# Split-half layout of the q and k channels without a swap matmul, and residual and bias folded into the gather of expert rows

### Which function is being tuned?

```python
B, L, D, H, T = 2, 2048, 256, 16, 8          # head width 16
xn = layernorm(x)
q, k, v = heads(xn @ w_qkv + b_qkv)          # (B, H, L, 16) each
# rotation of q and k, per head: the second 8 channels are the partners of the first 8
t1, t2 = t[..., :8], t[..., 8:]
t = concat([t1 * cos - t2 * sin, t1 * sin + t2 * cos])
o = softmax(q @ k.T / 4) @ v
attn = o @ w_out + b_out
expert = argmax(xn @ sign(tile_sigs).T)      # one of 8 per token
ffn = xn @ W[expert] + b[expert]
out = x + attn + ffn                         # float32
```

### What does the change do?

The columns of w_qkv for q and k are permuted on the way in, so that blocks 0 and 1 hold the first and the second halves of all q heads, and blocks 2 and 3 those of k. The rotation partner of a channel is then on the same partition of the neighbouring block. The permutation matmul, its PSUM tiles and its table go. VectorE forms `(qk_ps + bias) * sin` straight from PSUM and later adds it, scaled by plus or minus the channel scale, to the neighbour's cos product. The cos and sin products have four buffers, the steps behind them run two steps later, and the cos and sin tables are kept once and not per batch. Loads of head stacks take 2 x 8 rows instead of 16 adjacent ones.

At slot 29 of stage B x is loaded into the tile that the expert rows will fill, GpSimd adds the output bias in four instructions, and the 32 gathers add to the tile instead of writing it. Stage C then has one addition per tile, no loads of x, eight PSUM tiles; the denominators of the last head are moved from ScalarE's queue, and its normalisation signals each of its four chunks.

```diff
-            sp.dma_start(q_st[to, :], parts_dram[qa, bass.ds(row, DH), b * L:(b + 1) * L]).then_inc(signal, 16)
-            sp.dma_start(k_st[to, :], parts_dram[ka, bass.ds(row + D, DH), b * L:(b + 1) * L]).then_inc(signal, 16)
+            own = slice(b * L, (b + 1) * L)
+            sp.dma_start(q_st[to, :], rows(parts_dram, qa, 0, h, own)).then_inc(signal, 16)
+            sp.dma_start(k_st[to, :], rows(parts_dram, ka, 1, h, own)).then_inc(signal, 16)
...
+def move_den(engine, slot, o_acc, den, o_moved):
+
+    a = slot % 2
+    for c in range(QC):
+        engine.dma_start(den[a][VW * c:VW * (c + 1), :],
                      o_acc[a][VW * c + DH:VW * c + DH + 1, :].rearrange("a (p n) -> a p n", p=VW)).then_inc(o_moved[a], 16)
...
-                act.wait_ge(swap_mm, n + 1)
                 act.wait_ge(qcos_done, n + 1)
 
-                nc.scalar.activation(qk_sb[s % 2][:], qk_ps[s % 2][:], ACT.Identity, bias=bqk[:, m:m + 1],
+                nc.scalar.activation(qk_sb[s % 2][:], qk_ps[m][:], ACT.Identity, bias=bqk[:, m:m + 1],
                                      scale=qk_scale[:, m:m + 1]).then_inc(qk_done, 1)
...
-                if exists(i, s - 2):
-                    hi_part(i, s - 2)
-                if folds(i, s - 3):
-                    fold_hi(i, s - 3)
+                if exists(i, s - 4):
+                    hi_part(i, s - 4)
+                if folds(i, s - 5):
+                    fold_hi(i, s - 5)
...
-                pool.wait_ge(roped_done, n + 1)
-
-                pool.sem_inc(qk_seen, 1)
-                nc.gpsimd.tensor_tensor(qcos[s % 2][:], qk_sb[s % 2][:], cos_sb[:, bass.ds(G * GROUP, GROUP)],
+                if n >= MB:
+
+                    pool.wait_ge(roped_done, n - MB + 3)
+                nc.gpsimd.tensor_tensor(qcos[s % MB][:], qk_sb[s % 2][:], cos_sb[:, bass.ds(G % GROUPS * GROUP, GROUP)],
                                         ALU.mult).then_inc(qcos_done, 1)
...
+            def sin_product(i, s):
+                n, G, m = i * BODY + s, group(i, s), s % MB
                 if known_group(G, s, 1):
                     dve.wait_ge(more_tables_in, 32)
                 if s == 0 and i == 1:
 
                     dve.wait_ge(late_in, 16 * LATE)
-                dve.wait_ge(swap_mm, n + 3)
-
-                dve.wait_ge(roped_done, n + 1)
-                nc.vector.tensor_tensor(qsin[s % 2][:], sw_ps[s % 2][:], sin_sb[:, bass.ds(G * GROUP, GROUP)],
-                                        ALU.mult).then_inc(qsin_done, 1)
+                dve.wait_ge(qk_done, n + 1)
+                if n >= MB:
+
+                    dve.wait_ge(roped_done, n - MB + 4)
+                nc.vector.scalar_tensor_tensor(qsin[m][:], qk_ps[m][:], bqk_raw[:, m:m + 1], sin_sb[:, bass.ds(G % GROUPS * GROUP, GROUP)],
+                                               ALU.add, ALU.mult).then_inc(qsin_done, 1)
+
+            def rope_sum(i, s):
+                n, m = i * BODY + s, s % MB
+                other, scale = (m + 1, neg_scale) if m % 2 == 0 else (m - 1, qk_scale)
                 dve.wait_ge(qcos_done, n + 3)
-                dve.wait_ge(qsin_done, n + 3)
-
-                if later_step(i, s, 2):
+                dve.wait_ge(qsin_done, n + 3 + (m % 2 == 0))
+
+                if n >= 2:
                     dve.wait_ge(lo_done, n - 1)
-                nc.vector.tensor_tensor(roped[s % 2][:], qcos[s % 2][:], qsin[s % 2][:], ALU.add).then_inc(roped_done, 1)
+                nc.vector.scalar_tensor_tensor(roped[s % 2][:], qsin[other][:], scale[:, m:m + 1], qcos[m][:], ALU.mult,
+                                               ALU.add).then_inc(roped_done, 1)
 
             def step(i, s):
                 if s % MB == 0 and group_exists(i, s + MB):
                     norm(i, s + MB)
                 if exists(i, s - 1):
                     take_v(i, s - 1)
-                    rope_sum(i, s - 1)
+                    sin_product(i, s - 1)
+                if exists(i, s - 3):
+                    rope_sum(i, s - 3)
...
+                if exists(i, s - MB):
+
+                    pe.wait_ge(qk_done, i * BODY + s - MB + 1)
+                    pe.wait_ge(qsin_done, i * BODY + s - MB + 3)
                 for k in range(KD):
-                    last = nc.tensor.matmul(qk_ps[s % 2][:], wqk_sb[:, k, m * P:(m + 1) * P], xt_sb[g][:, k, :],
+                    last = nc.tensor.matmul(qk_ps[m][:], wqk_sb[:, k, m * P:(m + 1) * P], xt_sb[g][:, k, :],
                                             start=(k == 0), stop=(k == KD - 1))
...
-            def swap_halves(i, s):
-                pe.wait_ge(qk_done, i * BODY + s + 1)
-
-                pe.wait_ge(qsin_done, i * BODY + s + 1)
-                nc.tensor.matmul(sw_ps[s % 2][:], swap_sb[:], qk_sb[s % 2][:], start=True, stop=True).then_inc(swap_mm, 1)
...
+                if slot == X_AT:
+                    sp.wait_ge(vh_done, SLOTS)
+                    for g in range(X_PARTS):
+                        sp.dma_start(ffn_sb[:, g * XT:(g + 1) * XT, :], x_tiles[:, g * XT:(g + 1) * XT, :]).then_inc(x_back[g], 16)
...
-            pool.wait_ge(vh_done, SLOTS)
+            for g in range(X_PARTS):
+                own = ffn_sb[:, g * XT:(g + 1) * XT, :]
+                pool.wait_ge(x_back[g], 16)
+                nc.gpsimd.tensor_tensor(own, own, bout_row[:].unsqueeze(1).broadcast_to([P, XT, D]), ALU.add).then_inc(biased_x, 1)
             for c in range(2):
                 pool.wait_ge(y_stored[c], 16 * (1 + NT // 2))
+            pool.wait_ge(biased_x, X_PARTS)
             for n in range(TILES):
-                nc.gpsimd.indirect_dma_start(ffn_sb[:, n, :], None, y_dram,
-                                             bass.IndirectOffsetOnAxis(row_of[:, n:n + 1], 0)).then_inc(back_in, 16)
+                nc.gpsimd.indirect_dma_start(ffn_sb[:, n, :], None, y_dram, bass.IndirectOffsetOnAxis(row_of[:, n:n + 1], 0),
+                                             compute_op=ALU.add).then_inc(back_in, 16)
...
         @block.gpsimd
         def _(pool):
-            for n in range(TILES):
-                if n == TURN:
-                    normalise(pool, nc, LAST // GROUP_HEADS, o_t, rden_t, o_moved, rden_in, normed)
-                pool.wait_ge(x_in[n % TURN], 16 * (n // TURN + 1))
-                nc.gpsimd.tensor_tensor(x_sb[n % TURN][:], x_sb[n % TURN][:], bout_row[:], ALU.add).then_inc(xb_done, 1)
+            normalise(pool, nc, LAST // GROUP_HEADS, o_t, rden_t, o_moved, rden_in, normed)
...
-                if n == KT:
-                    pe.wait_ge(normed, SLOTS // GROUP_HEADS)
+                if b and t % (KT // QC) == 0:
+                    pe.wait_ge(normed, GROUPS_DONE + t // (KT // QC) + 1)
                 if n >= BUFS:
 
-                    pe.wait_ge(sum_done, n - BUFS + 1)
+                    pe.wait_ge(y_done, n - BUFS + 1)
...
-            def add_ffn(n):
+            for n in range(TILES):
+                if n == 3:
+                    take_rden(dve, nc, LAST, LAST % HEAD_BUFS, den, rden, o_moved, rden_done, rden_out)
                 dve.wait_ge(y_mm, n + 1)
                 if n >= BUFS:
 
-                    dve.wait_ge(y_done, n - BUFS + 1)
-                nc.vector.tensor_tensor(part_sum[n % BUFS][:], y_ps[n % BUFS][:, 0:D], ffn_sb[:, n, :],
-                                        ALU.add).then_inc(sum_done, 1)
-
-            def add_x(n):
-                dve.wait_ge(sum_done, n + 1)
-                dve.wait_ge(xb_done, n + 1)
-                if n >= TURN:
-
-                    dve.wait_ge(y_out[n % TURN], 16 * (n // TURN))
-                nc.vector.tensor_tensor(y_sb[n % TURN][:], part_sum[n % BUFS][:], x_sb[n % TURN][:], ALU.add).then_inc(y_done, 1)
-
-            for n in range(TILES + 1):
-                if n == 6:
-                    take_rden(dve, nc, LAST, LAST % HEAD_BUFS, den, rden, o_moved, rden_done, rden_out)
-                if n < TILES:
-                    add_ffn(n)
-                if n:
-                    add_x(n - 1)
+                    dve.wait_ge(y_out[n % BUFS], 16 * (n // BUFS))
+                nc.vector.tensor_tensor(y_sb[n % BUFS][:], y_ps[n % BUFS][:, 0:D], rest_sb[:, n, :], ALU.add).then_inc(y_done, 1)
...
```

More of the change, by code:

```diff
@@ L83, in build_tables @@
     cos, sin = np.cos(angles), np.sin(angles)
-    heads = P // DH
-    rope = np.stack([np.tile(np.concatenate([cos, cos]), (heads, 1)),
-                     np.tile(np.concatenate([-sin, sin]), (heads, 1))]).astype(np.float32)
+    rope = np.stack([np.tile(cos, (H, 1)), np.tile(sin, (H, 1))]).astype(np.float32)
     ident = np.eye(P, dtype=np.float32)
[L89 to L92, removed]
     rank = np.arange(T, 0, -1, dtype=np.float32)[None, :]
@@ L138, in routed_attention_kernel @@
         ident_h = keep("ident_h", [P, P], F16)
-        stage_a(nc, x, w_qkv, b_qkv, w_out, b_out, sigs_t, bqk_cols, rope, ident, swap, rank, dispatch, token_id,
```

(101 more changed lines are left out.)

53 lines of the change are left out of this document (27 added, 26 removed).

### Where does the old version spend its time?

One profiled execution on the slowest core, in us unless ns is written; L12 is line 12 of the kernel. 1 busy time (PEld: TensorE's weight loads), 2 busy tenths in 40 slices (PEclk: granted clock), 3 DMA queues, 4 the chain that ended last, 5 costly groups with the idle time before them and its releaser, 6 DMA issues. The chain is left out here.

```text
span 1551.4 us, 39552 instructions
## 1 busy us (share of the span) xinstructions
PE 1452.7 (94%) x13111; PEld 472.1 (30%) x13111; DVE 1254.9 (81%) x2719; ACT 1270.4 (82%) x1574; POOL 359.3 (23%) x457
## 2 busy tenths in 40 slices
PE   6997999999999899989999899989998999999997
PEld 3553222222222222222222222222222222233225
DVE  5777899798888788878888788878887888888607
ACT  4653179899999899989999799979998999999980
POOL 5986036100110031100110031001100211000707
PEclk9998589899999999999999999989999999999998
DMA  6544201311322122211322132223211123110416
GB/s 219 177 131 153 53 2 38 77 46 46 66 66 49 45 55 55 61 29 52 66 62 50 44 66 66 49 51 65 62 47 33 44 61 62 35 38 17 115 27 208
DMA packets 83528, 104.17 MB, mean 67 GB/s; under 512 B 31301, under 2 KB 65749, under 8 KB 82530
## 3 DMA queue, kind: packets, MB, share of 16 engines
q1 hardware_dynamic: 67104, 66.89, 16.8%
q0 software_dynamic: 10512, 29.44, 7.6%
q10 hardware_dynamic: 5682, 4.95, 1.2%
HBM read 71.93 MB, written 24.42 MB: 62 GB/s over the span
## 5 line engine op out<-in xcount | busy, mean ns | idle before, releaser
L1179 ACT ACTIVATE probs<-st_ps 128x1024 f32<-128x1024 f32 x1024 | 1018.4, 1038 | 29.6 <-PE st_ps L1403 13.4
L1206 DVE TENSOR_REDUCE chunk_max<-wide_ps 128x1 f32<-128x512 f32 x1276 | 847.6, 686 | 182.3 <-PE wide_ps L1389 171.9
L1418 PE MATMUL o_ps<-probs,vh 128*32 128x256 f32 x8192 | 664.7, 397 | 34.8 <-issue 18.2
L1403 PE MATMUL st_ps<-q_st,k_st 51*128 51x512 f16 x2048 | 643.4, 388 | 0.0
L1389 PE MATMUL wide_ps<-k_st,q_st 48*128 48x512 f16 x1276 | 468.3, 396 | 8.2 <-DVE chunk_max L1206 2.3
L1145 ACT ACTIVATE apart_abs<-wide_ps 128x512 f32<-128x512 f32 x384 | 232.7, 606 | 132.8 <-PE wide_ps L1389 108.4
L1389 PE MATMUL wide_ps<-f_st,q_st 48*128 48x512 f16 x768 | 304.7, 398 | 8.8 <-DVE chunk_max L1206 7.0
L1418 PEld LDWEIGHTS o_ps<-probs,vh 128*32 128x32 f32 x8192 | 162.3, 108 | 393.2 <-issue 331.4
L1212 DVE CUSTOM_DVE_ANT_0 fold_sum<-wide_ps,apart_abs 128x512 bf16<-128x512 f32 x384 | 261.6, 681 | 5.5 <-PE wide_ps L1389 3.2
L1389 PEld LDWEIGHTS wide_ps<-k_st,q_st 48*128 48x128 f16 x1276 | 115.6, 93 | 323.5 <-issue 201.3
L1087 POOL COPY vh<-v_sb 128x256 f32<-128x256 f32 x32 | 12.5, 396 | 807.7 <-ACT o_acc L1165 804.4
(11 more groups left out here) (141 smaller groups left out, 762.5 us busy)
## 6 DMA issues: line engine op xcount, KB each, us to landing
q_st<-qk_parts SPq DMA_DIRECT2D x192, 64.0 KB, 2.6
k_st<-qk_parts SPq DMA_DIRECT2D x192, 64.0 KB, 2.6
qk_parts<-parts SPq DMA_DIRECT2D x16, 512.0 KB, 3.0
ffn_sorted<-y_tile SPq DMA_DIRECT2D x40, 128.0 KB, 2.0
xn<-xn_sb SPq DMA_DIRECT2D x8, 512.0 KB, 4.0
o_t<-o_acc SPq DMA_DIRECT2D x128, 32.0 KB
rden_t<-rden SPq DMA_DIRECT2D x32, 128.0 KB, 2.6
out_dram<-y_sb SPq DMA_DIRECT2D x32, 128.0 KB, 2.7
```

Source lines behind the costliest of these rows:

```text
L1179: nc.scalar.activation(probs[kt % P_BUFS][:, half * (L // 2):(half + 1) * (L // 2)], st_ps[half][:], ACT.Exp, scale=scale).then_inc(exp_do ...
L1206: nc.vector.tensor_reduce(maxima[:, qt, j:j + 1], wide_ps[k % WIDE][:], AX_X, ALU.max).then_inc(wide_read, 1)
L1403: mm = nc.tensor.matmul(st_ps[half][:, c * 512:(c + 1) * 512].rearrange("p (c q) -> p c q", c=2), k_st[u][HALF:HALF + RA, kt * P:(kt + 1) ...
L1418: last = nc.tensor.matmul(o_ps[VW * c:VW * (c + 1), half * OQ:(half + 1) * OQ], vh[u][:, kt, :], probs[kt % P_BUFS][:, q:q + OQ], start=(k ...
```

### How long did it take before?

| | us |
|---|---|
| median of 3 runs (lowest, highest) | 1547.37 (1546.26, 1548.03) |
| profiled execution, time / span | 1553.24 / 1551.4 |
| TensorE / VectorE / ScalarE / GpSimd busy in the span | 1452.7 / 1254.9 / 1270.4 / 359.3 |
| GpSimd on the folds of stage A (three lines, 8 + 8 + 8 instructions) | 8.5 + 6.3 + 9.3 |
| first output addition of stage C (VectorE) starts | 1510.2 |
| last output addition of stage C starts, lasts | 1547.87, 0.64 |
| last row of x for stage C asked for at, lands after | 1543.58, 3.40 |
| last gather of expert rows in stage B starts | 1472.1 |

### What was predicted before the run?

The prediction took GpSimd, nearly as full as TensorE, to limit stage A's gain and TensorE to bound stage C. It summed 1547.4 - 6 (stage A) - 10.5 (stage C) = 1531 us, range 1524 to 1538.

### Faster or slower?

Slower: a run takes 2.0% more time than it did.

The changed kernel takes 1575.79 us (median of 6 runs, 1572.94 to 1582.37) against 1546.32 us (6 runs, 1543.79 to 1548.03): 29.5 us slower, ratio 1.0201, 95% interval 1.0181 to 1.022. The spans of the two profiled executions differ by as much, 1580.6 against 1551.4 us; each of the two executions took some 7 us more than the median of its kernel. Where the difference arises is read from five points of each trace.

The account below looks back on a forecast made before the run.

Parts of the forecast that it names:

- Stage B should keep its length: Claim that the change acts only in stages A and C, so stage B takes as long as before.
- I take 6 us off: Stage A: the net saving forecast, 6 us, after some latency from the deeper pipeline.
- some latency at the end: Stage A: the only cost forecast for the deeper rotation pipeline, with no size of its own.
- The 114 us: Stage A: its forecast length before the change, said to run from first cos product to last low part.
- the bound of 106 us: Stage A: about the least its 114 us were expected to fall to without the swap matmuls.
- the 108 us of GpSimd's own work: Stage A: GpSimd's cos products 43.8 us, low parts 40.2 us and folds 24.1 us, added up.
- 10.5 us expected: Stage C: saving forecast, the last addition ending near 1538 us rather than 1548.5.
- the 27 of the sum: Stage C: TensorE's matmuls at full clock, about 0.85 us per tile of four, 27 us for 32 tiles.
- VectorE and the DMA queues have room: Stage B: x load, bias additions and accumulating gathers were to fit into slots with room, counted as 0 us.
- The strongest way to the other side: End of stage B: slower accumulating gathers outlast the last head, hold the barrier 20 us or more, about 1552; slower 0.04.

### Why the prediction of 1531 us was wrong

The forecast was 15 to 16 us less; measured were 29.5 us more. The main cause is a part of the change that was given no price: the loads of the head stacks. With the q and k channels stored as first and second halves, the 16 rows of a head are 2 times 8 rows, and each of these DMAs keeps only as much as 2 of the 16 DMA engines busy: where they run alone the DMA share is 12.6% at 51 GB/s, against 41.6% at 113 GB/s before. With the same rows read as 8 times 2, so that the outermost dimension has 8 entries (outer extent 8), the kernel took 1556.1 us instead of 1575.8. With a 2-times-8 order put into the kernel before and nothing else changed, that one took 1566.9 us instead of 1546.1. So about 20 us of the rise lie there.

Point by point:

- **"Stage B should keep its length" was the first step that failed.** It took 16.7 us more, 10.0 of them in slot 1 and 4.4 in slot 29. TensorE waited 12.3 us in slot 1 for shift rows that came late through the backlogged queue, 2.3 before; with outer extent 8 the wait was 1.7 us. In the middle of the run these loads do lie in the background: the slots from 2 to 28 kept their lengths within 2 us. They do not at the two places where the pipeline is filled, the end of stage A, where the time from the last low part to the first GpSimd copy of stage B grew from 5.4 to 15.8 us, and slot 1.
- **"I take 6 us off" for stage A failed too, in the part that gave the deeper rotation pipeline only "some latency at the end".** Its last low part started 13.3 us later, not 6 us earlier. The work of the engines was forecast rightly: GpSimd's cos products and low parts took 44.2 and 39.6 us after the change, 43.8 and 40.2 before. But SyncE and VectorE issue in the order of their programs, and work that runs two steps later holds back what stands behind it. The store of a normalised group waited for the low parts of the group before, and ScalarE waited for that store for 20.4 us in all; TensorE starved and its granted clock fell to 0.84 between 60 and 80 us, where it had been 1.00. With the store issued ahead, and nothing else changed, the kernel took 8.4 us less. The next wait in line was the normalisation behind the rotation sum on VectorE. With that moved too, the loads at outer extent 8 and the bias left out, the last low part started at 137.6 us, 5.6 us earlier than in the kernel before: the 6 us were there, but behind two orders of issue that the prediction had not looked at.
- **Two readings behind the 6 us were off.** The 114 us were said to run from the first cos product to the last low part. They run from the first low part (30.3 us) to the end of the last; the first cos product starts at 20.9 us, and the stretch is some 123 us. And the bound of 106 us lies below the 108 us of GpSimd's own work that the prediction had added up. Neither made the miss.
- **The lower clock in stage A followed from the waits.** With both orders mended it was 1.00 in every window from 30 to 120 us, though TensorE was busy only 15.90 of 20 us between 60 and 80 us. So the removed matmuls were not missed as a filling that keeps the clock up, at least up to 120 us; from 120 to 135 us, when TensorE had little left to do (3.30 of 15 us), it was 0.66.
- **Stage C was right: 10.5 us expected, 11.9 measured.** Its matmuls were busy 27.9 us against the 27 of the sum, at clock 1.00, and no normalisation or load was waited for.
- **"VectorE and the DMA queues have room" for x, bias and gathers was wrong for the bias.** Four additions on GpSimd held up one VectorE instruction of 16 elements per partition, which took 2.23 instead of 0.18 us. TensorE stood for 2.18 us, came back at half clock, and slot 29 took 45.0 instead of 40.6 us. With the bias left out the slot took 40.6 us, and the kernel 1571.9 instead of 1575.8 us (the ranges of the two overlap, so the slot is the surer number). The load of x and the gathers did fit.
- **The strongest way to the other side was the wrong one.** The accumulating gathers are slower (1.55 us each on GpSimd against 0.946), but the last was issued at 1530.3 us and the last head ended at 1549.2, so they held nothing up. The range, 1524 to 1538, left out every way in which a load could get slower by its shape.

With the loads at outer extent 8, the store ahead and the bias added in 32 short instructions, the kernel gives the full output and takes 1551.9 us, still 5.8 us more than before. With both orders of issue mended and the bias left out it takes 1536.8 us, 9.4 us less than before, but its output lacks the bias. A complete kernel that is faster than before was not measured; where the bias could be added for less was not tried. In the kernel without the bias TensorE still waits 11.3 us for the first head stack (none is listed in the kernel before). Little of that is lost, as TensorE ends its projections at 126.0 us there, against 139.6 before. From the last low part to the first GpSimd copy of stage B it is 7.3 us, against 5.4 before. Whether these 2 us hang on the issue of 15 loads at 0.66 us each, 0.42 before, or on the share of the DMA engines was not tried.

### What carries over to other kernels?

A layout that makes a load's rows fall into 2 blocks can cost that load most of its DMA engines though the bytes and the number of DMAs stay the same: after every change of layout, look at the outer extent of each DMA that reads it, and at the DMA share of a stretch in which only those loads run. When steps are made to run later, list what stands behind them in each in-order queue, stores included, and put ahead what feeds the next group. Where an engine idles by a wait, follow the wait until it ends at something that is busy; here one repair only showed the next order that was at fault. A saving that the sums promise is only had once these orders let it through.

### What did the runs show of the hardware?

- DMAs issued back to back on SyncE's queue from 2 times 8 rows in DRAM to 16 rows in SBUF kept 12.6% and 12.7% (two kernels) of the time of the 16 DMA engines busy, as much as 2 engines; 27.6% with 8 times 2, 41.6% with 16 adjacent rows. The issue cost 0.59 us for 2 times 8 where nothing held it back, 0.42 for 16 adjacent rows and 0.66 for 8 times 2. So the slow order was not slow by its issue.
- A VectorE TENSOR_SCALAR of 128x16 from float32 to float16 in SBUF did not finish until GpSimd's run of additions in SBUF was over: it took 2.23 us when the last of four instructions of 4.57 us had 2.2 us to go, 5.98 us when a run of 32 of 0.735 us had 6.0 us to go, and 0.17 to 0.18 us with none. Not every VectorE instruction was held: in the same runs reductions from PSUM took their usual 0.69 us, and a reciprocal (128x16) and a reduction (128x64 to 128x16), both in SBUF, took their usual 0.25 and 0.20 us. The Trainium skill (SBUF — State Buffer, SBUF: two separate sides) calls the port pair that VectorE and GpSimd share an exclusive lock, which the first to start holds for its whole instruction while the other blocks. The trace agrees that this VectorE instruction blocks fully; but it blocked through some eight successive instructions of GpSimd, not one, and the measurement decides: cutting the work into short instructions did not shorten the wait.
- A gather of 128 rows of 1 KB that adds to its target took 1.55 us of GpSimd, one that writes took 0.946 us.
- A gap of 2.18 us on TensorE in slot 29 was followed by a window of 5 us at granted clock 0.50.
